# A two-layer token kernel on eight cores: window one tile behind instead of two, residual tile kept in SBUF, part of the convolution moved to ScalarE, wider max/min accumulation

## The chip, the cores and the metric

The kernel runs on the 8 cores of one Trainium2 chip. Each core computes one of the 8 batch elements (4096 tokens of 1024 features); the cores exchange nothing. The metric is the device time of the slowest core in microseconds (us).

## What is computed

```
x = x + layernorm(attn(layernorm(x)))          # gated linear recurrence
x = x + layernorm(ffn(layernorm(x)))

attn(x):  u = x W_in^T;  gates = silu(x W_sel_in^T) W_sel_out^T -> a, b, c, d
          h_t = sigmoid(a) * h_(t-1) + tanh(b) * u     # over the tokens
          y = tanh(c) * h + sigmoid(d) * u;  out = y W_out^T
ffn(x):   h = bit_linear(x, w1)                # 1024 -> 4096, 8-bit tokens, ternary weights
          h = silu(depthwise_conv(h, 3 taps over the tokens) + bias)
          out = bit_linear(h, w2)              # 4096 -> 1024
```

`bit_linear` scales each token by 127 over its largest absolute value, rounds it, and multiplies it with weights rounded to -1, 0 or 1. A token's scale needs its maximum over all 4096 hidden features before the second product can start.

## The kernel before

**Setup.** For some 412 us the weights are loaded, converted to bf16 and quantised. w1 stays in SBUF; the quantised w2 (8 MB) goes to a DRAM buffer `w2s` and is loaded again, 256 KB at a time, in each window.

**Two generators.** The 4096 tokens are 16 tiles of 256 (`attn_gen(i)`, i = 0 to 15), each of two halves of 128. `attn_gen(i)` computes the first layer of tile i and ends in the quantised, transposed input of the second. `win_gen(f)` (f = 0 to 16) computes the second layer for a window of 256 tokens that lies half a tile behind: the second half of tile f-1 and the first of tile f; windows 0 and 16 have one half only. A window reads 258 columns, so it needs a neighbouring token on either side: the copies at L829 and L831 (`V_halo`) set these, as the last thing of `attn_gen`.

**Order.** Every engine has one queue that is written out by hand, and waits stand in it as they are emitted. `run_interleaved` alternates the two generators at their `yield`s: eight stretches of tile i, eight of window i-2. Tiles 0 and 1 run alone, then 14 pairs (tile i with window i-2), then windows 14, 15 and 16 alone. Stretch by stretch a pair is:

| stretch | of the tile | of the window |
|---|---|---|
| 0 | transposes (L519) | output of the window before (`emit_z8b`), first product c = 0 to 7 |
| 1 | u and selector products (L539, L547: 48 matmuls) | c = 8 to 15 |
| 2 | gates (L570: 16 matmuls) | c = 16 to 23 |
| 3 | gates (L591: 16 matmuls), scan and y on VectorE (L605 to L624) | c = 24 to 31 |
| 4 | output product, its squares, statistics on GpSimd | maximum per token, scales, `bc2` |
| 5 | nothing | second product c = 0 to 11 |
| 6 | x2 = x + norm (L692), its statistics, the next tile's first norm | second product c = 12 to 31 |
| 7 | quantise (L794 to L804), transpose (L810), L822, halo (L829) | evacuation, squares, statistics |

**First product.** For each of 32 chunks c of 128 hidden features TensorE runs 8 matmuls into one of three slots of `pE` (L884), having waited for `A_evh[f][c-3]`. ScalarE copies the slot to one of four slots of `hpre` (L893), waiting from c = 4 on for `V_cv[f][c-4]`. After each fourth chunk VectorE does the convolution of these four: four `tensor_scalar` for the middle tap and bias (L911), then four `scalar_tensor_tensor` for each outer tap (L919, L927), all on 256 columns. The counter `V_cv` of all four chunks is that of the group's last instruction. ScalarE applies silu to the four chunks at once (L901), and VectorE then folds them into the running maximum `accP` and minimum `accN`, one 256-wide instruction for each chunk and accumulator with a drain behind each pair (L946, L948; the last four chunks at L963, L965).

**Second product.** Four matmuls of 512 columns a chunk (L1065), with weights from the two slots of `w2sb`; the load of chunk c+2 is issued by SyncE once chunk c is done (`issue_w2t`, L865). Its left operand is h4 rescaled by VectorE (L1034) and rounded by ScalarE (L1045) and GpSimd (L1049), two chunks at a time (`emit_pair`).

**The residual.** x2 has two slots a half-tile. Because it is needed by a window two tiles later, both halves go to a DRAM buffer `x2d` (L696) and come back in `emit_z8b` and at L850 through one tile `xrl`: GpSimd adds the first half (L1128), SyncE then issues the load of the second, and GpSimd adds that. SyncE's queue also holds the loads of x (L194), of w2 and the stores of the output (L1133), in the order written.

Of the kernel before, what the change touches and what calls it, by code (L numbers as in the profile page):

```python
# [60 lines left out]
def build_program(ntr=NT):  # L61
# [14 lines left out]
    x2d = nc.dram_tensor("x2d", [T_TOK, D], F32, kind="Internal").ap()  # L76
# [7 lines left out]
    with st_:  # L84
# [11 lines left out]
        wcons = sb("wcons", [128, 4], F32)  # L96
        stgA = sb("stgA", [128, 1024], F32)
# [4 lines left out]
        x2 = sb("x2", [128, 2 * 2048], F32)  # L102
        xrl = sb("xrl", [128, 1024], F32)
# [10 lines left out]
        hpre = sb("hpre", [128, 4 * 258], BF16)  # L114
        k2i = sb("k2i", [128, 2 * 512], I32)
        bc2 = sb("bc2", [128, 256], BF16)
        accP = sb("accP", [128, 256], BF16)
        accN = sb("accN", [128, 256], BF16)
        w2sb = sb("w2sb", [128, 2048], BF16)
        stt = sb("stt", [128, STT_COLS], F32)  # L120
        wtot = stt.ap()[0:1, C["MX"]:C["MX"] + 4]
        seedib = sb("seedib", [128, 4], I32)
        seedi = seedib.ap()[:, 0:2]
        seedp = seedib.ap()[:, 2:4]
        consts = sb("consts", [128, 4], F32)
        rcc = consts.ap()[:, 0:1]
        rccn = consts.ap()[:, 1:2]
        onec = consts.ap()[:, 2:3]
        halfc = consts.ap()[:, 3:4]
# [14 lines left out]
        xqv = xqw.ap().rearrange("p (b c w) -> p b c w", b=3, c=8)  # L144
# [15 lines left out]
        q.do("g", lambda e, S: e.memset(onec, 1.0))  # L160
        q.do("g", lambda e, S: e.memset(halfc, 0.5))
# [171 lines left out]
        for p in range(32):  # L333
# [4 lines left out]
            if p >= 1:  # L338
# [4 lines left out]
                bias=rcc), sem="ac")  # L343
# [17 lines left out]
            for h in range(2):  # L361
                if p >= 1 or h == 1:
# [5 lines left out]
                    bias=rcc), sem="ac")  # L368
# [103 lines left out]
        P_out, SO_cnt, SP_cnt, RL_cnt = Z2(), Z(), Z(), Z()  # L472
# [31 lines left out]
        def attn_gen(i):  # L504
# [30 lines left out]
            if i > 2:  # L535
                q.wait("t", "dv", V_bc2[i - 3])
# [42 lines left out]
            if i > 0:  # L579
# [6 lines left out]
                scale=halfc, bias=halfc),  # L586
# [47 lines left out]
            for s in range(NSUB):  # L634
                bank = pC if s == 0 else pD
                if s == 1:
                    if i >= 4:
                        q.wait("t", "ac", A_ffevD[i - 3])
# [18 lines left out]
            if i > 2 and SO_cnt[i - 3]:  # L657
                q.wait("a", "so", SO_cnt[i - 3])
# [25 lines left out]
            spn = "sp%d" % (i % 2)  # L684
# [104 lines left out]
            for s in range(NSUB):  # L789
                for h in range(2):  # L790
                    hi = 2 * s + h
                    if hi > 0:
# [9 lines left out]
                        onec, rccn, OP.mult, OP.add))  # L802
# [3 lines left out]
                        sc("G1", s), 0.0, OP.mult, OP.add), sem="gp")  # L806
# [9 lines left out]
                if s == 0 and i > 1:  # L816
                    q.wait("a", "pe", PE_w1[i - 2][31])
                if s == 0:
                    dst = xqv[:, i % 3, :, 129:257]
                else:  # L820
                    dst = xqv[:, (i + 1) % 3, :, 1:129]
# [4 lines left out]
            if i > 1:  # L826
                q.wait("v", "pe", PE_w1[i - 2][31])
            q.drain("v")
            q.op("v", lambda e, S, i=i: e.tensor_copy(  # L829
                xqv[:, (i + 1) % 3, :, 0], xqv[:, i % 3, :, 256]))  # L830
            V_halo[i] = q.op("v", lambda e, S, i=i: e.tensor_copy(  # L831
                xqv[:, i % 3, :, 257], xqv[:, (i + 1) % 3, :, 1]), sem="dv")
            if i == ntr - 1:
                q.drain("v")
                V_halo[i + 1] = q.op("v", lambda e, S: e.memset(
                    xqv[:, ntr % 3, :, 129:258], 0.0), sem="dv")

        def win_gen(f):
            pf = f % 3
# [38 lines left out]
            for c in range(32):  # L878
# [12 lines left out]
                if c >= 4:  # L891
                    q.wait("a", "dv", V_cv[f][c - 4])
# [336 lines left out]
```

How the kernel before makes its waits and increments, by code:

```python
    def op(self, qn, f, sem=None, k=1):  # L44
        if sem is None:
            self.q[qn].append(f)
            return None
        self.cnt[sem] += k
        self.q[qn].append(lambda e, S, f=f, sem=sem, k=k: f(e, S).then_inc(S[sem], k))
        return self.cnt[sem]
# [1 line left out]
    def wait(self, qn, sem, v):  # L52
        if not v:
            return
        self.q[qn].append(lambda e, S, sem=sem, v=v: e.wait_ge(S[sem], v))
```

## Time and profile before

| | us |
|---|---|
| median of 2 runs | 3567.56 (3565.06 to 3570.07) |
| the profiled run | 3570.06 |
| span of its slowest core, from first to last instruction | 3568.4 |
| spans of the eight cores | 3546.6 to 3568.4 |
| mean granted TensorE clock, core by core | 0.752 to 0.763 |
| TensorE matmuls busy | 1715.7 (48%) |
| VectorE busy | 1527.5 (43%) |
| ScalarE busy | 1212.6 (34%) |
| GpSimd busy | 532.0 (15%) |
| DMA, mean over the span | 82 GB/s |

The profile is that of the slowest core. Busy time is the union of an engine's instructions; in the rows below the number in square brackets is the engine's idle time before the instruction and what ended it, and x4 says that four equal instructions are merged into one row.

### The profile page before, as it was taken

What the parts mean: (1) busy time and instruction counts of PE and PEld (TensorE: products, weight loads), DVE (VectorE), ACT (ScalarE), POOL (GpSimd) and SP (SyncE); (2) the same over time, 40 slices, a digit from 0 to 9 for tenths busy, and PEclk for the clock granted to TensorE, in tenths of its full rate; (3) what the DMA queues carried; (4) which work ended last, traced back from release to release, by engine and by line L of the source; (5) the groups of instructions that cost most, each with busy time, mean ns of one, the idle gap of its engine ahead of it and who ended that gap; (6) DMA issues with size and microseconds to landing.
All of it is one profiled execution on the core that took longest, in us unless ns stands there. A gap on an engine that the chain in (4) does not pass through costs nothing.

```text
span 3568.4 us, 35905 instructions; the slowest of 8 cores (3546.6 to 3568.4 us)
## 1 busy us (share of the span) xinstructions
PE 1715.7 (48%) x8464; PEld 899.9 (25%) x8464; DVE 1527.5 (43%) x5274; ACT 1212.6 (34%) x1929; POOL 532.0 (15%) x816
## 2 busy tenths in 40 slices
PE   0000124465656565556565656564656565556553
PEld 0000113132323232323232323232323232223130
DVE  1034225545454545353536363626272717244261
ACT  1444433423333334242424242424242433222121
POOL 0000010202020202020202020212111121110102
PEclk9999956567778676868676867677767777778775
DMA  6777300212121222222222222222212121212213
GB/s 189 228 215 217 93 24 30 78 59 83 59 83 60 83 60 83 60 77 65 75 67 71 71 71 71 68 74 65 77 52 91 48 83 38 92 48 71 77 42 95
DMA packets 121918, 293.92 MB, mean 82 GB/s; under 512 B 13680, under 2 KB 13680, under 8 KB 121712
## 3 DMA queue, kind: packets, MB, share of 16 engines
q1 hardware_dynamic: 102416, 229.75, 21.6%
q10 hardware_dynamic: 13824, 41.95, 3.9%
q0 software_dynamic: 5472, 19.93, 2.0%
q8 instruction: 74, 1.21, 0.1%
q14 instruction: 132, 1.08, 0.1%
HBM read 249.63 MB, written 41.94 MB: 82 GB/s over the span
## 4 chain that ended last, share of the span: by engine, by line
PE 23%; DVE 22%; DMA 21%; ACT 11%; issue 9%; DVEq 8%; POOL 4%; ACTq 2%; POOLq 1%; SPq 0%
DMA w2sb<-w2s 14%; DVEq L58 8%; PE pE L884 6%; PE pD L1065 5%; PE pE L1065 4%; DVE h L919 4%; DVE h L927 3%; POOL h L1049 3%; DVE h L911 3%; DMA tad<-w2T 2%; DMA tbc<-w2T 2%; PE pC L547 2%; ACT hpre L893 1%; DVE accP L946 1%; PE pB L539 1%
## 5 line engine op out<-in xcount | busy, mean ns | idle before, releaser
L884 PE MATMUL pE<-xqw,w1t 128*128 128x258 bf16 x4352 | 600.4, 301 | 310.1 <-ACT hpre L893 304.9
L1065 PE MATMUL pD<-w2sb,h 128*128 128x512 bf16 x1024 | 422.9, 506 | 551.2 <-DMA w2sb<-w2s 374.1
L884 PEld LDWEIGHTS pE<-xqw,w1t 128*128 128x128 bf16 x4352 | 459.4, 107 | 436.4 <-issue 338.0
L1065 PE MATMUL pE<-w2sb,h 128*128 128x512 bf16 x1024 | 439.2, 523 | 45.6 <-DMA w2sb<-w2s 28.7
L893 ACT ACTIVATE hpre<-pE 128x258 bf16<-128x258 f32 x544 | 187.5, 385 | 568.6 <-DVE h L927 398.1
L1049 POOL TENSOR_SCALAR h<-k2i,consts 128x512 bf16<-128x512 int32 x272 | 268.6, 996 | 632.6 <-ACT k2i L1045 632.0
L829 DVE COPY xqw<-xqw 128x8 bf16<-128x8 bf16 x16 | 3.0, 185 | 785.6 <-ACT xqw L822 785.6
L1045 ACT ACTIVATE k2i<-h,consts 128x512 int32<-128x512 bf16 x272 | 192.8, 720 | 352.4 <-DVE h L1034 252.9
L1065 PEld LDWEIGHTS pD<-w2sb,h 128*128 128x128 bf16 x1024 | 74.4, 103 | 894.2 <-issue 893.6
L911 DVE TENSOR_SCALAR h<-hpre,cwt,cbt 128x256 bf16<-128x256 bf16 x544 | 157.9, 353 | 205.5 <-ACT hpre L893 200.6
L927 DVE SCALAR_TENSOR_TENSOR h<-hpre,cwt,h 128x256 bf16<-128x256 bf16 x544 | 227.3, 479 | 11.2 <-issue 1.3
L919 DVE SCALAR_TENSOR_TENSOR h<-hpre,cwt,h 128x256 bf16<-128x256 bf16 x544 | 227.3, 480 | 10.3
L822 ACT ACTIVATE xqw<-pC 128x1024 bf16<-128x1024 f32 x32 | 33.3, 1040 | 528.5 <-PE pC L810 528.5
L1065 PEld LDWEIGHTS pE<-w2sb,h 128*128 128x128 bf16 x1024 | 124.5, 124 | 264.7 <-issue 209.9
L519 PE MATMUL pC<-identb,xin1tm 128*128 128x128 bf16 x256 | 32.4, 307 | 288.7 <-ACT xin1tm L499 206.6
L421 DVE TENSOR_SCALAR stt<-stt 128x2 f32<-128x2 f32 (+1 forms) x33 | 5.5, 168 | 346.9 <-ACT stgA L1094 269.0
L946 DVE TENSOR_TENSOR accP<-accP,h 128x256 bf16<-128x256 bf16 x459 | 134.2, 292 | 38.4 <-issue 2.6
L1128 POOL TENSOR_TENSOR stgF<-xrl,stgF 128x1024 f32<-128x1024 f32 x32 | 75.8, 2368 | 482.1 <-ACT hpre L893 347.5
L421 POOL TENSOR_SCALAR stt<-stt 128x2 f32<-128x2 f32 x16 | 4.3, 269 | 932.2 <-ACT xin1tm L668 863.8
L800 POOL TENSOR_SCALAR stgb<-stgi,consts 128x512 bf16<-128x512 int32 x64 | 49.5, 773 | 573.3 <-ACT stgi L794 570.7
L948 DVE TENSOR_TENSOR accN<-accN,h 128x256 bf16<-128x256 bf16 x459 | 130.5, 284 | 0.0
L810 PE MATMUL pC<-identb,stgb 128*128 128x128 bf16 x256 | 30.0, 289 | 197.7 <-POOL stgb L804 197.7
(181 smaller groups left out, 2266.3 us busy)
## 6 DMA issues: line engine op xcount, KB each, us to landing
w2sb<-w2s SPq DMA_DIRECT2D x544, 256.0 KB, 2.7
tad<-w2T ACTq DMA_DIRECT2D x32, 512.0 KB, 5.1
xin<-x SPq DMA_DIRECT2D x16, 1024.0 KB, 8.9
tbc<-w2T ACTq DMA_DIRECT2D x32, 512.0 KB, 4.8
stgF<-w1T POOLq DMA_DIRECT2D x32, 512.0 KB, 4.8
stgF<-w1T SPq DMA_DIRECT2D x32, 512.0 KB, 4.9
x2d<-x SPq DMA_DIRECT2D x32, 512.0 KB, 5.0
xrl<-x2d SPq DMA_DIRECT2D x32, 512.0 KB, 4.4
```

What stands on the lines that cost most here:

```text
L58: self.q[qn].append(lambda e, S: e.drain())
L884: lambda e, S, c=c, k=k, off=off, pf=pf: e.matmul(pE[:, off:off + 258], w1t[:, 4096 * k + 128 * c:4096 * k + 128 * (c + 1)], xqv[:, pf, k, :],
L893: A_evh[f][c] = q.op("a", lambda e, S, c=c, off=off: e.activation(hpre[:, 258 * (c % 4):258 * (c % 4 + 1)], pE[:, off:off + 258], AF.Ident ...
L911: q.op("v", lambda e, S, cc=cc, hs=hs, hd=hd: e.tensor_scalar(hd, hs[:, 1:257], cwt[:, 3 * cc + 1:3 * cc + 2], cbt[:, cc:cc + 1], OP.mult, ...
L919: e.scalar_tensor_tensor(hd, hs[:, 0:256], cwt[:, 3 * cc:3 * cc + 1], hd, OP.mult, OP.add))
L927: e.scalar_tensor_tensor(hd, hs[:, 2:258], cwt[:, 3 * cc + 2:3 * cc + 3], hd, OP.mult, OP.add),
L946: q.op("v", lambda e, S, gsl=gsl: e.tensor_tensor(accP[:, :], accP[:, :], gsl, OP.max))
L948: q.op("v", lambda e, S, gsl=gsl: e.tensor_tensor(accN[:, :], accN[:, :], gsl, OP.min))
L1045: e.activation(ksl, psl, AF.Identity, bias=rcc), sem="ac")
L1049: e.tensor_scalar(psl, ksl, onec, rccn, OP.mult, OP.add),
L1065: coff=coff: e.matmul(bank[:, 512 * jj:512 * (jj + 1)], h4[:, 256 * c + 128 * s:256 * c + 128 * (s + 1)], w2sb[:, coff:coff + 512], start= ...
L1128: e.tensor_tensor(dst, xrl[:, :], dst, OP.add),
```

## The change

- **One tile behind.** The pairs are tile i with window i-1. Tile 0 runs alone, then 15 pairs, then windows 15 and 16 alone. `xqw`, the quantised input, has two slots instead of three. The indices of the waits move along (`V_bc2[i-3]` to `V_bc2[i-2]` and so on).
- **Residual in SBUF.** `x2` has five slots (two for first halves, three for second halves); `x2d`, `xrl`, their 64 transfers and their waits are gone. GpSimd's two additions of `emit_z8b` read x2 and follow each other directly. L692 waits for the addition that frees its slot.
- **Middle tap.** For even c ScalarE writes h4 straight from `pE` with tap as scale and bias as bias, one more instruction for each even chunk, and VectorE's L911 covers the odd chunks alone.
- **hpre** has five slots instead of four, and the wait is for `V_cv[f][c-5]`.
- **accP and accN** are 512 wide: two pairs of instructions for four chunks instead of four. At the end their halves are folded (two instructions and a drain) before the final one, which writes a tile `accF`.
- Small constants get tiles of their own, and a row on its way to `bc2` uses `s2row` in place of `tad`.

```diff
-        xqw = sb("xqw", [128, 3 * 8 * 258], BF16)
+        xqw = sb("xqw", [128, 2 * 8 * 258], BF16)
...
+        def x2slot(i, s):
+            return (i % 2) if s == 0 else 2 + (i % 3)
...
-                if i > 1 and s == 0:
-                    q.wait("v", spn, SP_cnt[i - 2])
+                if i > 1:
+                    q.wait("v", "gp", P_out[i - 2][1 - s])
...
-                q.wait("sy", "dv", P_x2[i][s])
-                q.wait("sy", spn, SP_cnt[i - 2] if i > 1 else 0)
-                SP_cnt[i] = q.op("sy", lambda e, S, s=s, i=i: e.dma_start(
-                    out=x2d[i * TT + 128 * s:i * TT + 128 * (s + 1), :],
-                    in_=x2s(i, s)), sem=spn, k=16)
...
-                if s == 0 and i > 1:
-                    q.wait("a", "pe", PE_w1[i - 2][31])
+                if s == 0 and i > 0:
+                    q.wait("a", "pe", PE_w1[i - 1][31])
...
-                if c >= 4:
-                    q.wait("a", "dv", V_cv[f][c - 4])
-                A_evh[f][c] = q.op("a", lambda e, S, c=c, off=off: e.activation(
-                    hpre[:, 258 * (c % 4):258 * (c % 4 + 1)], pE[:, off:off + 258],
+                if c >= 5:
+                    q.wait("a", "dv", V_cv[f][c - 5])
+                q.op("a", lambda e, S, c=c, off=off: e.activation(
+                    hpre[:, 258 * (c % 5):258 * (c % 5 + 1)], pE[:, off:off + 258],
                     AF.Identity), sem="ac")
+                if c % 2 == 0:
+                    if c == 0 and f > 0:
+                        q.wait("a", "pe", PE_w2[f - 1])
+                    q.op("a", lambda e, S, c=c, off=off: e.activation(
+                        h4[:, 256 * c:256 * (c + 1)], pE[:, off + 1:off + 257],
+                        AF.Identity, scale=cwt[:, 3 * c + 1:3 * c + 2],
+                        bias=cbt[:, c:c + 1]), sem="ac")
+                A_evh[f][c] = q.cnt["ac"]
...
-                    for cc in range(c - 3, c + 1):
+                    for cc in range(c - 2, c + 1, 2):
...
-                        for hh in range(4):
-                            gsl = h4[:, 256 * (cp - 3 + hh):256 * (cp - 2 + hh)]
+                        for hh in (0, 512):
+                            gsl = h4[:, 256 * (cp - 3) + hh:256 * (cp - 3) + hh + 512]
...
+            q.op("v", lambda e, S: e.tensor_tensor(
+                accP[:, 0:256], accP[:, 0:256], accP[:, 256:512], OP.max))
+            q.op("v", lambda e, S: e.tensor_tensor(
+                accN[:, 0:256], accN[:, 0:256], accN[:, 256:512], OP.min))
+            q.drain("v")
...
             q.wait("g", "ac", a_apF)
+            if have_a:
+                q.wait("g", "dv", P_x2[f - 1][1])
+            if have_b:
+                q.wait("g", "dv", P_x2[f][0])
+            q.drain("g")
             for s in subs:
-                if s == 1 and have_b:
-                    if have_a:
-                        q.wait("sy", "gp", P_out[f][0])
-                    q.wait("sy", "rl", RL_cnt[f])
-                    q.wait("sy", "sp%d" % (f % 2), SP_cnt[f])
-                    RL_cnt[f] = q.op("sy", lambda e, S, f=f: e.dma_start(
-                        out=xrl[:, :],
-                        in_=x2d[f * TT:f * TT + 128, :]), sem="rl", k=16)
-                q.wait("g", "rl", RL_cnt[f])
-                q.drain("g")
                 dst = stgF[:, 1024 * s:1024 * (s + 1)]
-                P_out[f][s] = q.op("g", lambda e, S, dst=dst:
-                                   e.tensor_tensor(dst, xrl[:, :], dst, OP.add),
+                x2src = x2s(f - 1, 1) if s == 0 else x2s(f, 0)
+                P_out[f][s] = q.op("g", lambda e, S, dst=dst, x2src=x2src:
+                                   e.tensor_tensor(dst, x2src, dst, OP.add),
...
-            if i > 1:
-                run_interleaved(attn_gen(i), win_gen(i - 2))
+            if i > 0:
+                run_interleaved(attn_gen(i), win_gen(i - 1))
```

## Rows read from the trace of the kernel before

**Rows 1.** The profiled page: the chain that ended last, its costliest lines.

```profile
DMA w2sb<-w2s 14%; DVEq L58 8%; PE pE L884 6%; PE pD L1065 5%; PE pE L1065 4%; DVE h L919 4%; DVE h L927 3%; POOL h L1049 3%; DVE h L911 3%; DMA tad<-w2T 2%; DMA tbc<-w2T 2%; PE pC L547 2%; ACT hpre L893 1%; DVE accP L946 1%; PE pB L539 1%
```

**Rows 2.** Windows: stretch, its us, each engine's busy us (instructions), clock, DMA.

```profile
497.00:577.00 80.00, 18.62 (x126) 12.81 (x127) 20.57 (x73) 27.57 (x37) 9.92 (x29) 0.59 0.11 33
...
748.30:3085.80 2337.50, 1341.26 (x6656) 708.04 (x6656) 1102.07 (x3853) 817.70 (x1325) 395.94 (x610) 0.74 0.23 69
...
3244.70:3402.00 157.30, 85.40 (x393) 41.69 (x394) 64.18 (x226) 36.43 (x67) 21.88 (x18) 0.76 0.23 67
```

**Rows 3.** Windows, stages of one pair (window 3): first and second product.

```profile
1108.00:1175.00 67.00, 48.28 (x346) 37.64 (x347) 49.99 (x158) 23.87 (x45) 4.74 (x2) 0.83 0.12 40
...
1194.00:1273.00 79.00, 49.54 (x136) 13.71 (x136) 20.01 (x83) 22.82 (x32) 17.41 (x20) 0.68 0.43 127
```

**Rows 4.** Timeline, turn from one pair to the next: halo copy, window 3's first matmul.

```profile
1102.40 0.19 DVE L829 COPY xqw<-xqw 128x8 bf16<-128x8 bf16 x1 [52.53 <-ACT xqw L822]
...
1108.85 0.42 PE L884 MATMUL pE<-xqw,w1t 128*128 128x258 bf16 x1
```

**Rows 5.** Timeline, one group of four chunks in window 14, which runs alone.

```profile
3112.71 0.94 ACT L893 ACTIVATE hpre<-pE 128x258 bf16<-128x258 f32 x3 [3.87 <-DVE h L927]
...
3115.77 1.12 DVE L911 TENSOR_SCALAR h<-hpre,cwt,cbt 128x256 bf16<-128x256 bf16 x4 [0.99 <-ACT hpre L893]
3116.96 1.67 DVE L919 SCALAR_TENSOR_TENSOR h<-hpre,cwt,h 128x256 bf16<-128x256 bf16 x4
...
3120.47 0.29 DVE L946 TENSOR_TENSOR accP<-accP,h 128x256 bf16<-128x256 bf16 x1
...
3121.00 3.74 PE L884 MATMUL pE<-xqw,w1t 128*128 128x258 bf16 x32 [1.32 <-ACT hpre L893]
...
3122.81 1.12 DVE L911 TENSOR_SCALAR h<-hpre,cwt,cbt 128x256 bf16<-128x256 bf16 x4
```

**Rows 6.** Groups of instructions by line and form: count, busy us, mean ns, idle before.

```profile
L911 DVE TENSOR_SCALAR h<-hpre,cwt,cbt 128x256 bf16<-128x256 bf16 x544 | 157.9, 353 | 205.5 <-ACT hpre L893 200.6
L946 DVE TENSOR_TENSOR accP<-accP,h 128x256 bf16<-128x256 bf16 x459 | 134.2, 292 | 38.4 <-issue 2.6
L692 DVE TENSOR_TENSOR x<-xin,stgA 128x1024 f32<-128x1024 f32 x16 | 19.6, 1225 | 109.3 <-ACT stgA L681 109.3
L620 DVE TENSOR_TENSOR tbc<-tbc,hsc 128x512 f32<-128x512 f32 x16 | 11.1, 693 | 1.5 <-issue 0.4
L893 ACT ACTIVATE hpre<-pE 128x258 bf16<-128x258 f32 x544 | 187.5, 385 | 568.6 <-DVE h L927 398.1 <-PE pE L884 169.5
L794 ACT ACTIVATE stgi<-x,stt 128x512 int32<-128x512 f32 x64 | 51.5, 804 | 75.7 <-POOL stgb L804 65.8 <-DVE stt L778 9.8
```

**Rows 7.** Timeline, VectorE in window 3: convolution starts of groups 0, 1, 2, 7.

```profile
1117.94 1.12 DVE L911 TENSOR_SCALAR h<-hpre,cwt,cbt 128x256 bf16<-128x256 bf16 x4 [5.41 <-ACT hpre L893]
...
1124.90 1.12 DVE L911 TENSOR_SCALAR h<-hpre,cwt,cbt 128x256 bf16<-128x256 bf16 x4 [2.33 <-ACT hpre L893]
...
1133.71 0.61 DVE L911 TENSOR_SCALAR h<-hpre,cwt,cbt 128x256 bf16<-128x256 bf16 x2 [2.04 <-ACT hpre L893]
...
1175.59 1.12 DVE L911 TENSOR_SCALAR h<-hpre,cwt,cbt 128x256 bf16<-128x256 bf16 x4 [0.90 <-ACT hpre L893]
```

**Rows 8.** Timeline, GpSimd's additions beside VectorE, in windows 3 and 4.

```profile
1115.27 2.35 POOL L1128 TENSOR_TENSOR stgF<-xrl,stgF 128x1024 f32<-128x1024 f32 x1 [15.49 <-ACT hpre L893]
...
1122.38 2.40 POOL L1128 TENSOR_TENSOR stgF<-xrl,stgF 128x1024 f32<-128x1024 f32 x1 [4.76 <-DMA xrl<-x2d]
...
1302.77 2.35 POOL L1128 TENSOR_TENSOR stgF<-xrl,stgF 128x1024 f32<-128x1024 f32 x1 [5.74 <-DMA xrl<-x2d]
...
1303.72 2.26 DVE L911 TENSOR_SCALAR h<-hpre,cwt,cbt 128x256 bf16<-128x256 bf16 x4 [2.32 <-ACT hpre L893]
```

**Rows 9.** Timeline, window 2's second product: x2d stores, and TensorE's longest wait.

```profile
1042.60 0.80 SPq L696 DMA_DIRECT2D x2d<-x  x2
...
1050.76 1.01 PE L1065 MATMUL pD<-w2sb,h 128*128 128x512 bf16 x2 [9.03 <-POOL h L1049]
```

More of the change, by code:

```diff
@@ L113, in build_program @@
         h4 = sb("h4", [128, 32 * 256], BF16)
-        hpre = sb("hpre", [128, 4 * 258], BF16)
+        hpre = sb("hpre", [128, 5 * 258], BF16)
         k2i = sb("k2i", [128, 2 * 512], I32)
         bc2 = sb("bc2", [128, 256], BF16)
-        accP = sb("accP", [128, 256], BF16)
-        accN = sb("accN", [128, 256], BF16)
+        accP = sb("accP", [128, 512], BF16)
+        accN = sb("accN", [128, 512], BF16)
+        accF = sb("accF", [128, 256], BF16)
+        s2row = sb("s2row", [1, 256], F32)
         w2sb = sb("w2sb", [128, 2048], BF16)
         stt = sb("stt", [128, STT_COLS], F32)
[L121 to L129, printed above, removed]
+        seedi = sb("seedi", [128, 2], I32)
+        seedp = sb("seedp", [128, 2], I32)
+        rcc = sb("rcc", [128, 1], F32)
+        rccn = sb("rccn", [128, 1], F32)
+        onec = sb("onec", [128, 1], F32)
+        halfc = sb("halfc", [128, 1], F32)
+        zeroc = sb("zeroc", [128, 1], F32)
         pB = ps_("pB", [128, 512], F32)
@@ L342, in build_program @@
                 scale=wcons[:, ctx.scale_col:ctx.scale_col + 1],
-                bias=rcc), sem="ac")
+                bias=rcc[:, 0:1]), sem="ac")
             ctx.gate[p % 2] = ("ac", a_an)
@@ L367, in build_program @@
                     scale=wcons[:, ctx.scale_col:ctx.scale_col + 1],
-                    bias=rcc), sem="ac")
+                    bias=rcc[:, 0:1]), sem="ac")
                 if h == 1:
@@ L534, in attn_gen @@
             q.wait("t", "ac", A_evT1[i])
-            if i > 2:
-                q.wait("t", "dv", V_bc2[i - 3])
+            if i > 1:
+                q.wait("t", "dv", V_bc2[i - 2])
             for n in range(2):
@@ L585, in attn_gen @@
                 tad[:, 0:512], tad[:, 0:512], AF.Identity,
-                scale=halfc, bias=halfc),
+                scale=halfc[:, 0:1], bias=halfc[:, 0:1]),
                 sem="ac")
@@ L636, in attn_gen @@
                 if s == 1:
-                    if i >= 4:
-                        q.wait("t", "ac", A_ffevD[i - 3])
+                    if i >= 3:
+                        q.wait("t", "ac", A_ffevD[i - 2])
                     elif i >= 1:
@@ L656, in attn_gen @@
             q.wait("a", "pe", PE_ao[i][1])
-            if i > 2 and SO_cnt[i - 3]:
-                q.wait("a", "so", SO_cnt[i - 3])
+            if i > 1 and SO_cnt[i - 2]:
+                q.wait("a", "so", SO_cnt[i - 2])
             if i > 0:
@@ L801, in attn_gen @@
                         bsl, stgi[:, :],
-                        onec, rccn, OP.mult, OP.add))
+                        onec[:, 0:1], rccn[:, 0:1], OP.mult, OP.add))
                     q.drain("g")
@@ L805, in attn_gen @@
                         bsl, bsl,
-                        sc("G1", s), 0.0, OP.mult, OP.add), sem="gp")
+                        sc("G1", s), zeroc[:, 0:1], OP.mult, OP.add), sem="gp")
                 q.wait("t", "gp", P_uq1[i][2 * s + 1])
@@ L960, in win_gen @@
             q.drain("v")
-            for cc in range(28, 32):
-                gsl = h4[:, 256 * cc:256 * (cc + 1)]
+            for hh in (0, 512):
+                gsl = h4[:, 256 * 28 + hh:256 * 28 + hh + 512]
                 q.op("v", lambda e, S, gsl=gsl: e.tensor_tensor(
@@ L1020, in win_gen @@
             q.wait("t", "dv", V_bc2[f])
-            if f + 2 < ntr:
-                q.wait("t", "ac", A_aoev[f + 2][1])
+            if f + 1 < ntr:
+                q.wait("t", "ac", A_aoev[f + 1][1])
             elif f > 0:
@@ L1090, in win_gen @@
             q.drain("a")
-            q.wait("a", "dv", P_x2[min(f + 2, ntr - 1)][0])
+            q.wait("a", "dv", P_x2[min(f + 1, ntr - 1)][0])
             for s in subs:
@@ L1145, in build_program @@
         for i in range(ntr):
-            if i > 1:
-                run_interleaved(attn_gen(i), win_gen(i - 2))
+            if i > 0:
+                run_interleaved(attn_gen(i), win_gen(i - 1))
             else:
-                for _ in attn_gen(i):
+                for _ in attn_gen(0):
                     pass
         if ntr > 0:
-            for f in range(max(0, ntr - 2), ntr + 1):
-                for _ in win_gen(f):
-                    pass
+            for _ in win_gen(ntr - 1):
+                pass
+            for _ in win_gen(ntr):
+                pass
             emit_z8b(ntr)
```

84 lines of the change are left out of this document (37 added, 47 removed).

## The prediction

> **What bounds the kernel now.** I read the page first: no engine is busy for half the span, and the chain that ended last is spread over loads of w2, TensorE, VectorE and waits [rows 1]. So the question is not which engine is full but which stretches follow one another. The table of windows cuts the span [rows 2]: tile 1 alone takes 80.0 us; the 13 pairs between 748.3 and 3085.8 take 2337.5, or 179.8 each; a window alone 157.3. Of a pair the first product is 67 us and the second 79; the scales between them and the turn to the next pair are the rest [rows 3]. In the second product DMA is busy 43% of the time against 12% in the first, and TensorE waits for the 256 KB loads; in the first VectorE is busy for 50.0 of 67 us.
>
> Within the first product a group of four chunks is a loop between ScalarE and VectorE. In window 14 convolutions start at 3115.77 and 3122.81, 7.04 apart: 4.70 of convolution (to 3120.47), then four accumulation pairs, 2.34 with the small gap before the next. ScalarE could not refill `hpre` earlier: its three copies at 3112.71 waited for the convolution's last instruction (L927) [rows 5]. Where these copies and the fourth chunk's matmuls take longer than the accumulation, VectorE idles: 200.6 us before L911 over the run [rows 6], in window 3 for example 2.33 and 2.04 before groups 1 and 2 [rows 7].
>
> **One tile behind.** It puts one more pair in place of one tile alone and one window alone: 179.8 - 80.0 - 157.3 = -57.5 us [rows 2]. This needs the pair to stay as long as it is. Window i-1 now needs the halo copy that tile i-1 made just before; but the first product stands behind it in the old order too. The copy is made at 1102.40 and the next first product starts at 1108.85, held by transposes and evacuations that remain [rows 4]: the cover is 6.3 us, and I cost the new dependence at nothing. Every other wait moves with its window, to the same place in the pair. Beyond 6.3 us of delay each microsecond would cost 15, once for each pair.
>
> **Residual in SBUF.** The 64 transfers go, and SyncE's queue is freed of their waits. In the second product the stores were issued at 1042.60, but TensorE waits until 1050.76 for GpSimd's rounding (9.03 us), not for a load [rows 9]; and that wait, behind VectorE's statistics in its queue, stays. So the stores lie under it. In the first product the load between the two GpSimd additions kept the second one back by 4.76 us, to 1122.38, after a first at 1115.27 [rows 8]; nobody waits for it but the output. Gain on the path: nothing. There is a price instead: the second addition will now start at about 1117.7, right where the convolution of group 0 starts (1117.94) [rows 7, 8]. In window 4 such a meeting is seen: an addition ran from 1302.77 to 1305.12, and VectorE's L911 from 1303.72 took 2.26 instead of 1.12 for four, its first held until the addition was over [rows 8]. I charge almost a whole addition, 2.2 us, for each of 16 windows: 35 us.
>
> The Trainium skill (SBUF — State Buffer, "SBUF: two separate sides") states that this port pair is an exclusive lock held for the whole instruction, against a VectorE operation in a two-port mode or with two SBUF inputs. The trace agrees for L911, with the 1.14 us just named. By that rule the later of the two always pays; the rule would give the same charge, or none where VectorE comes first and GpSimd waits.
>
> **Middle tap and accumulation, one group.** Two L911 take 0.61 us where four take 1.12 [rows 7]: the convolution goes from 4.70 to 4.19. A wide accumulation isn't in the trace. Two float32 forms, 693 ns for 512 columns and 1225 for 1024, give 1.04 ns a column and 160 ns fixed; the bf16 form at 292 ns for 256 columns [rows 6] is then 160 + 132, two columns in that time. 256 more columns add 132 ns at this pace and 266 at the other. A pair takes 0.55 now; wide, 0.82 or 1.1, and two of them 1.65 or 2.2 instead of 2.19. I take 1.65, because it is the same operation and type. A VectorE-bound group is then 4.19 + 1.65 + 0.15 = 6.0 instead of 7.04.
>
> The Trainium skill (VectorE: DVE Perf Modes, "The perf-mode tier table") gives 1224 ns for such an operation on 2048 bf16 columns, two results a cycle. By it the wide form would be about 0.42 us, and a group 6.0.
>
> **ScalarE's extra instruction.** It lies between the copy of 258 columns from PSUM at 385 ns and L794, 512 columns with tap and bias from pointers, at 804 [rows 6]; by their nearness in size I take 0.45. ScalarE is busy for 23.9 us of the 67 [rows 3], and 16 of these add 7. What matters is how much follows the convolution. With five slots the copy of chunk 4g no longer waits for the convolution of group g-1, so its matmul slot is free early and chunk 4g+3 is multiplied before that convolution ends. After it come only copies 4g+1, 4g+2 with its extra, and 4g+3: 0.28 + 0.28 + 0.3 + 0.39 = about 1.3 (0.28 from three copies in 0.94 [rows 5]), under 1.65 of accumulation. At the dear end, 0.8, it would be 1.7, just level. So the idle time before groups goes down to 0.15, except before group 1, where nothing is accumulated: 1.5 instead of 2.33.
>
> **The sum for a pair.** From group 0 to group 7 window 3 takes 57.65 (1117.94 to 1175.59) [rows 7]. After:
> - groups 0 to 1: 4.19 + 1.5 + 2.2 for the port = 7.9 (6.96 before)
> - groups 1 to 2: 5.8 instead of 8.81. The 48 matmuls of stretch 1 and 32 of its own stand before group 2, and at 0.117 each (32 in 3.74 [rows 5]) that is 9.4 us. I estimate that they begin 3 us after group 0, when VectorE has run two thirds of its convolution; they are done at 12.4, before 13.7
> - the five others: each loses 0.51 + 0.54, and together the 2.6 idle us that were left, -7.9
>
> That is 0.9 - 3.0 - 7.9 = -10.0. I take 9.4, leaving 0.6 for halts on TensorE's clock, which is granted at 0.83 in this stage [rows 3]. What comes behind group 7 is held in a pair by the squares on ScalarE and gains nothing; the two fold instructions (0.57) eat what two wide pairs save there. In a lone window all seven steps count with the port's price: -0.3 for group 1's, -1.2 after, and -1.05 five times: 6.7, and 1.1 behind group 7, since no squares stand there: 7.8.
>
> Total: 3568.4 - 57.5 - 15 x 9.4 - 2 x 7.8 = 3354.3 us of span. The profiled run was 1.7 above its span and the median 2.5 below that run, so **3353 us**, 6.0% less.
>
> **Rivals.**
> 1. *The accumulation or the port costs more.* Wide instructions at the slow pace take back 0.55 for six groups of a window and once behind them: 3.8 x 17 = 65, giving 3418. For it: no wide bf16 row. Against: the split of 292 above.
> 2. *TensorE at its low clock sets the first product.* At 1.2 instead of 2.4 GHz a matmul takes twice the 0.117. Then groups 0 to 2 last about 3 + 80 x 0.234 = 21.7 us instead of 13.7, 8 us more: 3473 if in all 15 pairs, 3413 if in half of them. For it: 0.83 is a mean of the two levels. Against: TensorE idled a third of the stage's time with the clock at 0.83, and the fifth slot shortens its waits, so it should be granted more and not less.
> 3. *The first product doesn't shrink*: ScalarE's copies end after the accumulation again, and only the missing tile and window are won: 3510. It would need ScalarE's burst to be 1.0 longer than I make it. Against: 23.9 busy of 67.
> 4. *Slower:* the halo copy comes late and the short lag exposes each tile's tail. It has 6.3 us of cover [rows 4]; to end above 3639 with the other gains it needs 19 us more a pair, 25 in all. I see nothing that would delay it so.
> 5. *More is won*: no collision at the port (-35) and a higher clock: 3300 to 3320.
>
> **Numbers.** My forecast, 3320 to 3390, has 0.5; rival 5 0.12; rival 1 0.14; rival 2 0.14; rival 3 0.07; rival 4 0.03. The range 3300 to 3430 takes in rivals 1 and 5 and part of 2. About 2% is what a measurement of this kernel can tell from no change: faster means below 3496, slower above 3639. Faster 0.91, same 0.06, slower 0.03.
>
> **What would show it.** Right: 15 pairs of about 170, a lone tile of 80 once; convolution starts 6.0 apart in lone windows; L946 at about 430 ns; L911 272 times, its first in a window held by L1128; idle time before L911 below 130 us, of which 17 times the 5.41 before group 0 [rows 7] are 92; second products of 77 us as before. Wrong: L946 above 500 ns; groups still 7 apart with ScalarE's copies just before; a granted clock below 0.8 in the first product; more than 8 us between L829 and the first L884 that follows it.

## The result, and where the time went

The changed kernel takes 3315.36 us (median of 9 runs, 3308.64 to 3344.66) against 3569.61 for the kernel before (8 runs): a ratio of 0.9295, 95% interval 0.9269 to 0.9321. I had forecast 3353, in a range of 3300 to 3430. The direction, the parts and the range held; the gain was 254 us where I had summed up 214.

The page of the changed kernel, its span, its first section and two of its costliest groups:

```profile
span 3315.6 us, 34871 instructions; the slowest of 8 cores (3285.9 to 3315.6 us)
PE 1615.5 (49%) x8414; PEld 859.8 (26%) x8464; DVE 1425.2 (43%) x4492; ACT 1319.0 (40%) x2201; POOL 537.6 (16%) x817
...
L906 DVE TENSOR_SCALAR h<-hpre,cwt,cbt 128x256 bf16<-128x256 bf16 x272 | 111.3, 451 | 136.8 <-ACT hpre L880 125.4 <-issue 1.5
L886 ACT ACTIVATE h<-pE,cbt,cwt 128x256 bf16<-128x256 f32 x272 | 155.7, 572 | 0.0
```

ScalarE went from 34% of the span to 40%; the other engines moved by a point at most. L906 answers to L911 of [rows 6]: half the instructions, and 125.4 us of waiting for `hpre` instead of 200.6. All idle time before it is 136.8 us, where the prediction had named less than 130 as a sign of being right. L886 is the middle tap on ScalarE.

The table of windows, by the same cuts as [rows 2] (14 pairs; window 15; window 16 with the kernel's end) and as [rows 3] (first and second product of window 3). The columns are those of [rows 2]:

```profile
655.60:3007.90 2352.30, 1357.07 (x7126) 727.61 (x7166) 1103.97 (x3507) 968.27 (x1652) 433.70 (x657) 0.75 0.21 62
3007.90:3159.90 152.00, 86.59 (x390) 41.04 (x394) 59.35 (x183) 44.07 (x85) 21.76 (x18) 0.74 0.22 63
3159.90:3315.60 155.70, 71.15 (x326) 33.33 (x328) 61.70 (x204) 45.32 (x85) 24.07 (x19) 0.62 0.22 65
...
997.00:1051.00 54.00, 42.50 (x346) 34.53 (x345) 42.76 (x112) 29.26 (x58) 4.65 (x2) 0.92 0.09 30
1071.00:1148.00 77.00, 45.42 (x124) 12.59 (x127) 20.19 (x84) 22.82 (x32) 17.83 (x20) 0.71 0.40 116
```

A pair takes 168.0 us instead of 179.8. The first product went from 67 us to 54 with the same number of matmuls, and TensorE's clock in it from 0.83 to 0.92. The second product is what it was: from its first matmul to the end of its last one 77.60 us before and 77.54 after, as means over windows 1 to 12 (in window 3 it is 77.7 and 76.6; the stretches of the two tables are cut a little wider or narrower).

From the starts of the convolutions in each window (the first row of each group at L911 or L906) I worked out the stages of a pair, as means over windows 1 to 12 of the slowest core; before is on the left:

| us | before | changed |
|---|---|---|
| first matmul to convolution of group 0 | 8.08 | 8.43 |
| groups 0 to 1 | 7.52 | 7.62 |
| groups 1 to 2 | 10.30 | 5.85 |
| groups 2 to 3, 3 to 4, 4 to 5 | 7.25, 7.08, 7.65 | 5.96, 5.96, 5.93 |
| groups 5 to 6 (the scan lies in it) | 11.75 | 10.57 |
| groups 6 to 7 | 7.51 | 5.93 |
| group 7 to the rescaling of h4 (L1034) | 16.05 | 14.82 |
| rescaling to the next first matmul | 97.28 | 97.42 |
| whole | 180.47 | 168.48 |

So 15 pairs gained 12.0 each (180 us, if the three pairs outside the mean gained as much), the two lone windows 6.2 and 10.7 (17 us), and the exchange of a lone tile and a lone window for a pair 57.5. That is 254; the spans differ by 252.8.

### The profile page after: what moved, and what is told of

It is laid out like the page before. It is cut to its first block, busy times and chain, and to the rows that moved or that the text cites. A ratio compares the mean times of both kernels' runs of the same rounds, so it can differ in the third digit from the quotient of the medians.

```text
span 3315.6 us, 34871 instructions; the slowest of 8 cores (3285.9 to 3315.6 us)
## 1 busy us (share of the span) xinstructions
PE 1615.5 (49%) x8414; PEld 859.8 (26%) x8464; DVE 1425.2 (43%) x4492; ACT 1319.0 (40%) x2201; POOL 537.6 (16%) x817
## 3 DMA queue, kind: packets, MB, share of 16 engines
q1 hardware_dynamic: 93200, 196.19, 20.2%
## 4 chain that ended last, share of the span: by engine, by line
DMA 22%; DVE 22%; PE 18%; ACT 13%; issue 10%; DVEq 8%; POOL 4%; ACTq 2%; POOLq 1%; SPq 0%
DMA w2sb<-w2s 14%; DVEq L58 8%; PE pD L1065 5%; PE pE L871 4%; PE pE L1065 4%; DVE h L914 4%; POOL h L1049 3%; DVE h L922 3%; DMA tad<-w2T 3%; DMA tbc<-w2T 2%; DVE h L906 2%; DMA w2s<-selh 1%; DVE accP L941 1%; ACTq L58 1%; POOLq L58 1%
## 5 line engine op out<-in xcount | busy, mean ns | idle before, releaser
L871 PE MATMUL pE<-xqw,w1t 128*128 128x258 bf16 x4352 | 569.2, 293 | 111.9 <-ACT hpre L880 60.8
L1049 POOL TENSOR_SCALAR h<-k2i,onec,rccn 128x512 bf16<-128x512 int32 x272 | 267.0, 990 | 589.3 <-ACT k2i L1045 589.3
L880 ACT ACTIVATE hpre<-pE 128x258 bf16<-128x258 f32 x544 | 199.1, 388 | 348.5 <-DVE h L922 264.0
L1045 ACT ACTIVATE k2i<-h,rcc 128x512 int32<-128x512 bf16 x272 | 192.8, 720 | 350.5 <-DVE h L1034 253.6
L922 DVE SCALAR_TENSOR_TENSOR h<-hpre,cwt,h 128x256 bf16<-128x256 bf16 x544 | 227.3, 480 | 11.2 <-issue 1.3
L914 DVE SCALAR_TENSOR_TENSOR h<-hpre,cwt,h 128x256 bf16<-128x256 bf16 x544 | 227.4, 480 | 10.7 <-issue 0.4
L906 DVE TENSOR_SCALAR h<-hpre,cwt,cbt 128x256 bf16<-128x256 bf16 x272 | 111.3, 451 | 136.8 <-ACT hpre L880 125.4
L886 ACT ACTIVATE h<-pE,cbt,cwt 128x256 bf16<-128x256 f32 x272 | 155.7, 572 | 0.0
L797 POOL TENSOR_SCALAR stgb<-stgi,onec,rccn 128x512 bf16<-128x512 int32 x64 | 49.5, 774 | 572.9 <-ACT stgi L791 569.8
L1124 POOL TENSOR_TENSOR stgF<-x,stgF 128x1024 f32<-128x1024 f32 x32 | 74.5, 2350 | 354.7 <-ACT hpre L880 297.3
L896 ACT ACTIVATE h<-h 128x1024 bf16<-128x1024 bf16 x119 | 127.4, 1070 | 0.0
L1034 DVE TENSOR_TENSOR h<-h,bc 128x256 bf16<-128x256 bf16 x544 | 112.6, 282 | 3.1 <-DVE bc L1016 3.1
```

Source lines behind the costliest of these rows:

```text
L871: lambda e, S, c=c, k=k, off=off, pf=pf: e.matmul(pE[:, off:off + 258], w1t[:, 4096 * k + 128 * c:4096 * k + 128 * (c + 1)], xqv[:, pf, k, :],
L880: q.op("a", lambda e, S, c=c, off=off: e.activation(hpre[:, 258 * (c % 5):258 * (c % 5 + 1)], pE[:, off:off + 258], AF.Identity), sem="ac")
L886: q.op("a", lambda e, S, c=c, off=off: e.activation(h4[:, 256 * c:256 * (c + 1)], pE[:, off + 1:off + 257], AF.Identity, scale=cwt[:, 3 * ...
L896: "a", lambda e, S, cp=cp: e.activation(h4[:, 256 * (cp - 3):256 * (cp + 1)], h4[:, 256 * (cp - 3):256 * (cp + 1)], AF.Silu),
L906: q.op("v", lambda e, S, cc=cc, hs=hs, hd=hd: e.tensor_scalar(hd, hs[:, 1:257], cwt[:, 3 * cc + 1:3 * cc + 2], cbt[:, cc:cc + 1], OP.mult, ...
L914: e.scalar_tensor_tensor(hd, hs[:, 0:256], cwt[:, 3 * cc:3 * cc + 1], hd, OP.mult, OP.add))
```

## The experiments

Each kernel ran beside the kernel before on its own chip, where that one took 3579 to 3587 us; so I compare ratios to it. The quotient of two medians can differ from the ratio given by up to 0.002. The changed kernel's ratio is 0.9295, and 0.01 is 36 us. The last two columns and the groups are means over windows 1 to 12 of the slowest core, in us.

| run | ratio (95%) | group 0-1, 1-2, 2-3 | group 0 to 7 | a pair |
|---|---|---|---|---|
| changed kernel | 0.9295 (0.9269 to 0.9321) | 7.62, 5.85, 5.96 | 47.82 | 168.48 |
| e1: before, lag alone | 0.9839 (0.981 to 0.9868) | 7.78, 10.28, 7.28 | 59.30 | 181.19 |
| e5: e1 with fifth slot | 0.9634 (0.9582 to 0.9685) | 5.96, 8.99, 7.07 | 54.92 | 176.85 |
| e4: changed, four slots | 0.9785 (0.9737 to 0.9834) | 9.44, 9.88, 7.60 | 58.90 | 180.81 |
| e2: changed, narrow accumulators | 0.9487 (0.9456 to 0.9518) | 7.64, 6.42, 6.57 | 51.50 | 173.76 |
| e3: changed, all taps on VectorE | 0.9441 (0.9413 to 0.9469) | 7.92, 6.20, 6.51 | 51.13 | 172.73 |
| e6: changed, residual in DRAM | 0.9269 (0.9236 to 0.9302) | 5.74, 7.55, 5.93 | 47.68 | 168.77 |
| e7: changed, split wait | 0.9237 (0.9174 to 0.9299) | 6.57, 6.25, 5.96 | 47.19 | 168.55 |
| e8: changed, nine pairs ahead | 0.9085 (0.9041 to 0.9128) | 7.55, 6.00, 5.96 | 47.90 | 164.63 |
| e9: changed, quantise first | 0.903 (0.899 to 0.9071) | 7.36, 5.99, 5.96 | 47.73 | 163.18 |
| e10: e7, e8 and e9 together | 0.8822 (0.8794 to 0.885) | 6.55, 6.27, 5.96 | 47.24 | 158.55 |

### e1: the lag alone

```diff
-        xqw = sb("xqw", [128, 3 * 8 * 258], BF16)
+        xqw = sb("xqw", [128, 2 * 8 * 258], BF16)
...
-                run_interleaved(attn_gen(i), win_gen(i - 2))
+                run_interleaved(attn_gen(i), win_gen(i - 1))
```
(with the indices of the waits moved as in the change)

> The kernel before, with the window one tile behind instead of two and nothing else; the residual still goes through DRAM, the middle taps stay on VectorE, four slots of hpre, narrow accumulators. My theory: one pair (179.8) takes the place of a lone tile (80.0) and a lone window (157.3), and the pair keeps its length: 3510 us, pairs of 178 to 181. Rival, the short lag exposes the end of each tile: pairs longer by 2 us or more, above 3535. Rival, the shorter lag also shortens the pair: below 3495.

Measured: 3527.07 us beside 3583.2; by the ratio that is 58 us less (0.0161 of 3583.2), and pairs of 181.2. The exchange gave what the three rows of the windows say. The pair kept its length within 0.7 us, so nothing leaned on the second tile of lag.

### e2 and e3: VectorE's two reliefs, each taken back

```diff
-                        for hh in (0, 512):
-                            gsl = h4[:, 256 * (cp - 3) + hh:256 * (cp - 3) + hh + 512]
+                        for hh in range(4):
+                            gsl = h4[:, 256 * (cp - 3 + hh):256 * (cp - 2 + hh)]
```
(and at the end of a window four narrow pairs in place of two wide ones and the folds)

> The changed kernel with accumulators 256 wide again, four pairs of instructions for four chunks. My theory (VectorE sets the group): six groups of 0.54 us in each of 17 windows, and nothing behind them in a pair: 55 us more, 3370, groups of 6.5. Rival, ScalarE's copies set the group and the accumulation has slack: less than 20 us more, groups still 5.9 to 6.0.

```diff
-                if c % 2 == 0:
-                    if c == 0 and f > 0:
-                        q.wait("a", "pe", PE_w2[f - 1])
-                    q.op("a", lambda e, S, c=c, off=off: e.activation(
-                        h4[:, 256 * c:256 * (c + 1)], pE[:, off + 1:off + 257], ...
...
-                    for cc in range(c - 2, c + 1, 2):
+                    for cc in range(c - 3, c + 1):
```

> The changed kernel with all middle taps on VectorE again; five slots and wide accumulators stay. My theory (VectorE sets the group): 0.51 us for seven groups in 17 windows, 61 us more, 3376, groups of 6.4. Rival, the extra ScalarE instruction (572 ns, 272 times) costs as much as it saves: 3300 to 3325.

Measured: 69 us more (55 expected) and groups of 6.55 without the wide accumulators, 52 us more (61 expected) and groups of 6.5 without the tap on ScalarE. Both theories held and both rivals fell: with five slots, what VectorE does in a group is on the path. The wide form in the changed kernel, by lines and forms:

```profile
L941 DVE TENSOR_TENSOR accP<-accP,h 128x512 bf16<-128x512 bf16 x221 | 93.9, 425 | 18.2
```

425 ns against the 292 for half the columns [rows 6]: the 160 + 2 x 132 = 424 taken from the two float32 rows. The 0.42 us that the prediction had estimated from the Trainium skill (VectorE: DVE Perf Modes, "The perf-mode tier table") agrees.

### e4 and e5: the fifth slot, taken from the change and given to the kernel before

```diff
-                if c >= 5:
-                    q.wait("a", "dv", V_cv[f][c - 5])
+                if c >= 4:
+                    q.wait("a", "dv", V_cv[f][c - 4])
```
(with `hpre` four slots wide; e5 is the opposite edit, made in e1)

> The changed kernel with four slots of hpre again and the wait for the convolution four chunks back. My theory: chunk 4g is then copied only after the convolution of group g-1, and chunk 4g+3 is multiplied after that; what follows a convolution grows from 1.3 to 2.1 us and more, over the 1.65 of the accumulation, and groups 1 to 2 lose their early start: groups of about 6.5, groups 1 to 2 of 8 or more, some 6 us a window, 3400 to 3430 against the 3315 of the changed kernel. Rival, the slot is worth little, because VectorE is the bound either way: less than 30 us more.

> The kernel before with the shorter lag and the fifth slot of hpre alone; taps, accumulators and DRAM residual as before. My theory: VectorE's instructions for a group stay at 7.04, and only the idle time before its convolutions goes, 7.65 us in a pair less 0.8 to 1.5 that groups 0 to 1 keep: 6 us for each pair against e1_lag_alone, ratio 0.956 to 0.962. Rival, the slot only helps together with the shorter VectorE work: ratio 0.975 or more.

Measured: with four slots the changed kernel loses 175 us (0.0490 of 3579), where I had expected 85 to 115, and is left at 0.9785, hardly better than the lag alone (0.9839). Given to e1, the slot brings 73 us (0.0205); its 0.9634 lies just outside the 0.956 to 0.962 expected, with an interval that reaches into them, and the rival (0.975 or more) fell. The slot's worth with the two reliefs of VectorE is more than twice its worth without. The reliefs, with the residual in SBUF and the new small tiles (constants, `accF`, `s2row`), bring 121 us with the slot and 19 without it, and the 19 are not clear of noise: the two intervals overlap. This is the one part on which the others depend. The 121 are the 69 and 52 of e2 and e3 by themselves; with the 58 of the lag and the 73 of the slot they make 252, the whole gain.

The timeline of e4 in window 15, which runs alone, from one convolution to the next (L880 copies to `hpre`, L886 is the tap, L906 starts the convolution):

```profile
3219.46 0.42 DVE L941 TENSOR_TENSOR accP<-accP,h 128x512 bf16<-128x512 bf16 x1
3219.46 0.39 ACT L880 ACTIVATE hpre<-pE 128x258 bf16<-128x258 f32 x1 [3.35 <-DVE h L922]
3219.74 0.56 ACT L886 ACTIVATE h<-pE,cbt,cwt 128x256 bf16<-128x256 f32 x1
...
3220.44 3.81 PE L871 MATMUL pE<-xqw,w1t 128*128 128x258 bf16 x17 [3.14 <-ACT h L886]
...
3222.47 0.39 ACT L880 ACTIVATE hpre<-pE 128x258 bf16<-128x258 f32 x1 [1.17 <-PE pE L871]
...
3222.96 0.60 DVE L906 TENSOR_SCALAR h<-hpre,cwt,cbt 128x256 bf16<-128x256 bf16 x2 [1.92 <-ACT hpre L880]
...
3229.84 0.61 DVE L906 TENSOR_SCALAR h<-hpre,cwt,cbt 128x256 bf16<-128x256 bf16 x2 [1.04 <-ACT hpre L880]
```

With four slots the copy of the group's first chunk waits for the convolution (3.35), TensorE waits for that copy and its tap (3.14) before it may begin the group's fourth chunk, ScalarE waits for this one, and VectorE stands idle for 1.92 us. The 17 matmuls of the row took 3.81 us, 0.22 each and so at the clock's lower level; before the next group, where 32 took 3.74, VectorE is idle for 1.04. That is what the reliefs had taken off a group (0.51 and 0.54): groups here are 6.88 apart, against 7.05 before the change. The same in the changed kernel's window 15:

```profile
3040.53 0.66 ACT L880 ACTIVATE hpre<-pE 128x258 bf16<-128x258 f32 x2 [2.63 <-DVE h L922]
3040.87 0.42 DVE L943 TENSOR_TENSOR accN<-accN,h 128x512 bf16<-128x512 bf16 x1
3041.06 3.74 PE L871 MATMUL pE<-xqw,w1t 128*128 128x258 bf16 x32 [1.96 <-ACT hpre L880]
3041.08 0.57 ACT L886 ACTIVATE h<-pE,cbt,cwt 128x256 bf16<-128x256 f32 x1
...
3041.53 0.40 ACT L880 ACTIVATE hpre<-pE 128x258 bf16<-128x258 f32 x1
...
3042.27 0.60 DVE L906 TENSOR_SCALAR h<-hpre,cwt,cbt 128x256 bf16<-128x256 bf16 x2
...
3046.46 0.42 DVE L941 TENSOR_TENSOR accP<-accP,h 128x512 bf16<-128x512 bf16 x1
```

Two copies, a tap and a copy follow the convolution, done at 3041.93, and VectorE starts at 3042.27 without idling; no matmul stands in that chain.

### e6 and e7: the residual, and the port that GpSimd and VectorE share

e6 is the changed kernel with `x2d`, `xrl` and their transfers as they were before, and with the small constants, `accF` and `s2row` as before too. e7:

```diff
-            q.wait("g", "ac", a_apF)
...
             for s in subs:
+                q.wait("g", "ac", ap[s])
+                q.drain("g")
```

> The changed kernel with the residual through DRAM as before: everything else of the change is in. It tells what keeping the residual in SBUF is worth. My theory: the two GpSimd additions no longer follow each other, the second comes some 5 us later and meets the convolution of group 1 only in part, so groups 0 to 1 take 5.7 to 6.8 instead of 7.9: 3280 to 3300 us, faster than the changed kernel. Rival, DRAM transfers cost time in the second product or in the queue: 3330 or more. Rival, the collision only moves: 3315.

> The changed kernel, in which each of GpSimd's two additions waits for ScalarE's scaling of its own half instead of both. They start 1.1 us earlier, so the second one holds VectorE's first convolution 1.1 us less. If the charge is the shared port: groups 0 to 1 go from 7.9 to 6.8, 16 windows, 18 us less, 3297 against 3315. If the 7.9 comes from something else (ScalarE, matmuls): no change.

The timeline of the changed kernel in window 3 shows what I had charged, 2.2 us at the first convolution of a window:

```profile
1003.63 4.65 POOL L1124 TENSOR_TENSOR stgF<-x,stgF 128x1024 f32<-128x1024 f32 x2 [15.22 <-ACT hpre L880]
...
1005.87 2.76 DVE L906 TENSOR_SCALAR h<-hpre,cwt,cbt 128x256 bf16<-128x256 bf16 x2 [5.04 <-ACT hpre L880]
...
1013.73 0.60 DVE L906 TENSOR_SCALAR h<-hpre,cwt,cbt 128x256 bf16<-128x256 bf16 x2 [1.59 <-ACT hpre L880]
```

Two additions in one row to 1008.28, and two L906 in 2.76 us instead of 0.60. In e7 each addition starts behind its own half; the same place:

```profile
1001.39 2.35 POOL L1126 TENSOR_TENSOR stgF<-x,stgF 128x1024 f32<-128x1024 f32 x1 [0.16 <-issue]
1002.38 1.71 DVE L906 TENSOR_SCALAR h<-hpre,cwt,cbt 128x256 bf16<-128x256 bf16 x2 [5.04 <-ACT hpre L880]
```

Held 1.05 us less, and groups 0 to 1 shrink by just that (7.62 to 6.57). But groups 1 to 2 grow by 0.40, so 0.6 a window is left of it. A pair as a whole shows none of it, and the ratio's interval overlaps the changed kernel's. So it is shown that GpSimd's addition makes groups 0 to 1 last 7.6, and a gain in time from moving it is not shown.

e6 came out level with the changed kernel: 0.9269, with an interval of 0.9236 to 0.9302, where I had expected 0.920 to 0.925. Groups 0 to 1 are free (5.74), but the second addition meets the next convolution, here with all its length, in e6's window 5:

```profile
1347.13 2.74 DVE L919 TENSOR_SCALAR h<-hpre,cwt,cbt 128x256 bf16<-128x256 bf16 x2 [1.59 <-ACT hpre L893]
1347.17 2.35 POOL L1141 TENSOR_TENSOR stgF<-xrl,stgF 128x1024 f32<-128x1024 f32 x1 [6.52 <-DMA xrl<-x2d]
```

It had waited 6.52 us for its load instead of the 4.76 and 5.74 of [rows 8], just long enough, and groups 1 to 2 take 7.55: groups 0 to 2 together 13.3, against the changed kernel's 13.5. The rival that the collision only moves was right. Keeping the residual in SBUF is worth nothing measurable here: 33.6 MB less of DMA traffic, and no time beyond the noise. The small tiles, which e6 takes back as well, have no worth of their own that shows either.

### e8, e9, e10: the waits that the change left

e8 prepares nine pairs before the tile's statistics, e9 puts the quantising of both halves before the first transpose, e10 has both and e7's edit:

```diff
-            for p2 in range(6):
+            for p2 in range(9):
...
+            for s in range(NSUB):
                 q.wait("t", "gp", P_uq1[i][2 * s + 1])
                 q.wait("t", "ac", A_aoev[i][0] if s == 0 else A_evT2[i][0])
```

> The changed kernel, in which nine instead of six pairs of the left operand of the second product are prepared before the tile's statistics enter VectorE's queue. If TensorE's wait of 9 us in each pair stands for VectorE's statistics and nothing else, 12 more us of matmuls and loads cover it: second products 8 to 9 us shorter in 15 pairs, about 3185. Rival, the statistics are pushed back by as much as is won and the wait only moves to the tile's quantising or to the next tile: less than 40 us.

> The changed kernel with one loop split in the last stretch of a tile: ScalarE and GpSimd quantise all four quarters of the tile before the first of its two transposes is evacuated, so the second half is quantised during the second product and not after it. In the turn between pairs TensorE waits 6.9 us for GpSimd before the second transpose. My reading is that this wait is on the path: 5 to 7 us in each of 15 pairs and 1 lone tile, 3215 to 3240 against 3315. Rival: the turn is held by the evacuations and squares of the window on ScalarE as well, so less than 30 us come off.

> The changed kernel with the three edits together: nine pairs ahead, the additions each behind their own half, and the quantising before the transposes. The first two measured 0.9085 and 0.9237 against the changed kernel's 0.9295 of the kernel before. If they add, with 5 to 7 us a pair from the third: ratio 0.872 to 0.885, some 3120 to 3160. If the third fails, 0.902.

The waits of TensorE that they address, in the changed kernel (second product of window 3; turn behind it):

```profile
1106.74 1.01 PE L1065 MATMUL pD<-w2sb,h 128*128 128x512 bf16 x2 [7.96 <-POOL h L1049]
...
1156.10 1.01 PE L807 MATMUL pC<-identb,stgb 128*128 128x128 bf16 x8 [6.95 <-POOL stgb L801]
```

In e9 the second transpose waits 1.33 us, for ScalarE alone:

```profile
1134.04 1.01 PE L808 MATMUL pC<-identb,stgb 128*128 128x128 bf16 x8 [1.33 <-ACT xqw L820]
```

e9 gains 95 us (0.0265 of 3587): 5.3 us a pair, as its theory said. e8 gains 75 us, not the 130 expected. The wait of 8 us is gone from all pairs, but from the issue of the load for chunk 12 to that for chunk 20 it is 20.2 us against 25.5, only 5.3 less. And the first chunk of the product is done 1.2 later (6.6 against 5.4 us behind the first L1034), because VectorE's 18 instead of 12 rescalings in a row hold GpSimd's first rounding: in window 3 it begins 1.55 us behind the first L1034 in both kernels and lasts 1.61 us in the changed kernel and 2.82 in e8, to 0.64 us behind the end of the run both times. While TensorE stood still, two chunks of w2 had landed, and the wait took the place of waits for loads that now appear: over the run TensorE's waits for GpSimd in the second products fall from 203 us to 97, and those for loads rise from 395 to 426. The 5.3 less 1.2 account for the 3.9 us a pair. e10 is the best kernel of the study, with a ratio of 0.8822 (0.872 to 0.885 expected): 12% below the kernel before and 5% below the changed one.

## Why the prediction was right, and what it mis-sized

- **What bounds the kernel.** Right: the first product was VectorE's loop with ScalarE, the second product didn't move (97.28 to 97.42 from its rescaling to the next pair).
- **One tile behind, -57.5.** Right: 58 us alone (e1). The 6.3 us of cover were enough (in the changed kernel the first matmul of windows 2 to 13 starts 6.0 us or more after the halo copy does), and rival 4 fell.
- **Residual in SBUF, nothing on the path.** Right as a mechanism, and the 2.2 us at the port is what the trace shows. What I took for the price of the change was not one against the kernel with DRAM: e6 pays the same at the next group.
- **Wide accumulation 1.65 for two pairs, convolution 4.19.** Right: a convolution of 4.19 (3042.27 to 3046.46), 425 ns, groups of 5.93 to 5.96 against 6.0.
- **ScalarE's tap, 0.45.** Its instruction is 572 ns, but the next begins some 0.45 after it starts (3041.08 to 3041.53). The burst behind a convolution lasts 1.40 (3040.53 to 3041.93), where the sum had about 1.3: it put 0.3 in the place of its own 0.45. It fits under the accumulation all the same.
- **Groups 0 to 7, -9.4 a pair: mis-sized.** For window 3 the groups were right: from 57.65 to 48.16, so 9.5. But I carried window 3 to all pairs, and it was among the fastest. Windows 1 to 12 took 59.06 in the mean, and after the change 47.82: 11.2 saved. What differed before was the clock of TensorE between groups 0 and 2, where the mean window took 17.8 us and window 3 took 15.8; from group 2 to 7 window 3 was 0.6 slower than the mean. The table of windows for that stretch before the change, in windows 7 and 3 (the clock is the third number from the end):

```profile
1837.90:1856.70 18.80, 15.33 (x114) 12.29 (x113) 11.00 (x33) 5.46 (x12) 2.81 (x2) 0.82 0.40 141
1117.90:1133.70 15.80, 13.31 (x118) 11.37 (x116) 10.77 (x32) 5.42 (x12) 2.40 (x1) 0.97 0.48 167
```

  The timeline of TensorE in the same two windows: chunk 7 of the first product, and u.

```profile
1843.36 1.88 PE L884 MATMUL pE<-xqw,w1t 128*128 128x258 bf16 x8 [3.47 <-ACT hpre L893]
1845.03 3.62 PE L539 MATMUL pB<-xin1fm,winT_b 128*128 128x256 bf16 x16
...
1123.20 1.06 PE L884 MATMUL pE<-xqw,w1t 128*128 128x258 bf16 x8 [2.49 <-ACT hpre L893]
1124.09 1.91 PE L539 MATMUL pB<-xin1fm,winT_b 128*128 128x256 bf16 x16
```

  Of windows 1 to 13 ten took 17.7 to 18.9 us here, at 0.82 to 0.90, and only three, window 3 among them, 15.8. In the ten TensorE had waited 3.47 us for a slot before chunk 7, and the matmuls behind it ran at the lower level (16 of u in 3.2 to 3.6 us); in the three it had waited 2.5 and they ran at the upper one (1.91). The fifth slot took that wait away: with it alone (e5) no wait above 0.3 us stands before chunk 7, and u takes 1.91 to 2.28. After the change groups 0 to 2 take 13.6 us at a clock of 1.0 in most windows. I had put the clock down as a possible loss (rival 2) and kept 0.6 us for it. It lies behind the 1.4 by which the mean pair gained more than window 3 would tell; window 3 itself is 0.3 above the mean afterwards.
- **Behind group 7, nothing in a pair: wrong.** It gained 1.2. I had said that the squares on ScalarE hold it. Before the change (a timeline of window 2) and after it (window 2 too), the first evacuation of the output product and the last silu:

```profile
997.82 1.02 ACT L653 ACTIVATE stgA<-pC 128x1024 f32<-128x1024 f32 x1 [0.37 <-PE pC L644]
999.58 1.02 ACT L661 ACTIVATE stgF<-pD 128x1024 f32<-128x1024 f32 x1 [0.64 <-PE pD L644]
1002.87 1.04 ACT L956 ACTIVATE h<-h 128x1024 bf16<-128x1024 bf16 x1
```

```profile
883.87 1.04 ACT L656 ACTIVATE stgA<-pC 128x1024 f32<-128x1024 f32 x1
884.87 1.05 ACT L664 ACTIVATE stgF<-pD 128x1024 f32<-128x1024 f32 x1
888.19 1.04 ACT L951 ACTIVATE h<-h 128x1024 bf16<-128x1024 bf16 x1
```

  The evacuations had waited for TensorE (0.37 and 0.64), which now runs its chunk 31 earlier. From the first evacuation to the silu it is 4.3 us instead of 5.05, so ScalarE is no longer late, and what counts is VectorE's own work. The squares were a second limit of nearly the same length, not a wall: the lone windows 14 and 15, which have no output product of a tile beside them, took 15.80 before the change against a pair's 16.05, and windows 15 and 16 take 14.65 after it.
- **The fifth slot.** The prediction named its mechanism but priced it only in idle time saved. It did not say that without it the other two edits bring almost nothing; e4 shows that.

The two mis-sized terms, 11.2 instead of 9.4 and 1.2 instead of 0, less 0.35 before group 0 and 0.14 in the rest, make 2.6 us a pair, 39 us in all; the rest of the 254 against 214 is the lone windows, 17 us where the sum had 15.6.

## What to carry to other kernels

Where engines hand work round in a loop through a few slots, shorten the wait chain first: one more slot was worth 73 us alone and 175 with lighter work, and the lighter work without it 19, which is within the noise. A typical window is the mean of many, not the one that was easiest to read; a spread between equal windows is itself a term, here TensorE's clock. And before a wait is removed, ask what it was hiding: the 8 us gap in the second product hid loads, and paid back only half.

## What the runs showed of the hardware

I had priced GpSimd's hold on VectorE from one form, L911. In e5 it held the other as well. The instructions of its line L919, a `scalar_tensor_tensor` with two SBUF inputs; duration min/median/max:

```profile
L919 DVE SCALAR_TENSOR_TENSOR h<-hpre,cwt,h x544: 470/480/2577, 508.6 to 3357.4; 128x256 bf16<-128x256 bf16 x182
```

Six of them took 2.4 to 2.6 us, each while a GpSimd addition of 2.35 us ran. The Trainium skill (SBUF — State Buffer, "SBUF: two separate sides") names instructions with two SBUF inputs, against a GpSimd operation that reads SBUF, beside those of the two-port modes; the trace agrees.

The hold goes the other way too. GpSimd's rounding (L1049) of 772 ns, the median of 272, lasted 5.66 us in the lone windows 15 and 16 of the changed kernel, while VectorE ran 25 rescalings (L1034) in a row. It ended 0.65 us behind the last of them, as in e8, and not between two.
